# Decoder layer on eight cores: host-laid-out bias and mask vectors, one projection moved in PE's order, two buffers for the split x

## The diff under test

- The bias, mask and weight vectors that every partition needs (`v_b`, `l_b`, `tbw`, `mask`) are repeated 128 times by the host's layout, so that each partition loads its own row; before, all 128 partitions read the same bytes. The loads move as many bytes into SBUF as before.
- The load of the third piece (the second projection's weights) stands right behind the second, ahead of the first load of `v_b`; `qk_b` is loaded one place earlier.
- PE no longer runs the 8 calls of `keep_warm` before the second scores. The third projection of q and k (`qk_proj(2)`) runs ahead of the second scores instead of behind them.
- `x_hi` and `x_lo` have two buffers. The next group's x is split in step 5 instead of 7, and waits for the group before the last instead of the last.

```diff
-        x_hi, x_lo = sb("x_hi", [DC, T], F32R), sb("x_lo", [DC, T], F32R)
+        x_hi, x_lo = sb("x_hi", [2, DC, T], F32R), sb("x_lo", [2, DC, T], F32R)
...
-                sp.dma_start(mask_sb[:, :, :], mask[g].partition_broadcast(P)).then_inc(mk_loaded, 16)
+                sp.dma_start(mask_sb[:, :, :], mask[g]).then_inc(mk_loaded, 16)
...
-                sp.dma_start(vb_sb[:, u * D:(u + 1) * D], v_b[u * D:(u + 1) * D].partition_broadcast(P))\
-                  .then_inc(vb_loaded[u], 16)
+                sp.dma_start(vb_sb[:, u * D:(u + 1) * D], v_b[u]).then_inc(vb_loaded[u], 16)
...
             piece(0)
+            sp.dma_start(qkb_sb[:, :, :], qk_b).then_inc(qkb_loaded, 16)
             piece(1)
-            sp.dma_start(qkb_sb[:, :, :], qk_b).then_inc(qkb_loaded, 16)
+            piece(2)
             values_bias_in(0)
-            for i in range(2, 6):
+            for i in range(3, 6):
                 piece(i)
...
-            sp.dma_start(lb_sb[:, :], l_b.partition_broadcast(P)).then_inc(w_small, 16)
-            sp.dma_start(tbw_sb[:, :], tbw.partition_broadcast(P)).then_inc(w_small, 16)
+            sp.dma_start(lb_sb[:, :], l_b).then_inc(w_small, 16)
+            sp.dma_start(tbw_sb[:, :], tbw).then_inc(w_small, 16)
...
+            def qk_proj_early(i):
+                if i == 2:
+                    qk_proj(i)
+
+            def qk_proj_more(i):
+                if i != 2:
+                    qk_proj(i)
...
             def scores_self(i):
-
-                if i == 1:
-                    keep_warm(WARM_GAP)
                 pe.wait_ge(qk_evac, i + 1)
...
             for n in range(ALL_STEPS):
+                turn(qk_proj_early, n, 0)
                 turn(scores_self, n, 1)
...
-                turn(qk_proj, n, 0)
+                turn(qk_proj_more, n, 0)
...
-                act.wait_ge(qk_mm, past(STEPS * g))
-                act.wait_ge(v_mm, past(VU * g))
-                act.copy(x_hi[:, :, :], x_raw[:, :, :]).then_inc(xh_ready, 1)
+                act.wait_ge(qk_mm, past(STEPS * (g - 1)))
+                act.wait_ge(v_mm, past(VU * (g - 1)))
+                act.copy(x_hi[:, g % 2, :, :], x_raw[:, :, :]).then_inc(xh_ready, 1)
...
-                turn(next_x_part, n, 7, STEPS)
+                turn(next_x_part, n, 5, STEPS)
...
-                turn(next_x_rest, n, 7, STEPS)
+                turn(next_x_rest, n, 5, STEPS)
```

More of the change, by code:

```diff
@@ L387, in qk_proj @@
                                     [lambda c: wqk_hi[:, s, c, j, :], lambda c: wqk_lo[:, s, c, j, :]],
-                                    [lambda c: x_hi[:, c, :], lambda c: x_lo[:, c, :]])
+                                    [lambda c: x_hi[:, g % 2, c, :], lambda c: x_lo[:, g % 2, c, :]])
                 last.then_inc(qk_mm, 1)
+            def qk_proj_early(i):
[4 more added lines that the diff above has]
+                    qk_proj(i)
             def v_proj(n):
@@ L400, in v_proj @@
                     last = product3(v_bank(n)[:, b * D:(b + 1) * D],
-                                    [lambda c: x_hi[:, c, tok], lambda c: x_lo[:, c, tok]],
+                                    [lambda c: x_hi[:, g % 2, c, tok], lambda c: x_lo[:, g % 2, c, tok]],
                                     [lambda c: wv_hi[:, u, c, :], lambda c: wv_lo[:, u, c, :]])
@@ L763, in x_rest_first @@
                 dve.wait_ge(xh_ready, 1)
-                dve.tensor_tensor(x_lo[:, :, :], x_raw[:, :, :], x_hi[:, :, :].bitcast(F32), ALU.subtract)\
+                dve.tensor_tensor(x_lo[:, 0, :, :], x_raw[:, :, :], x_hi[:, 0, :, :].bitcast(F32), ALU.subtract)\
                    .then_inc(xl_ready, 1)
@@ L971, in next_x_rest @@
                 pool.wait_ge(xh_ready, g + 2)
-                pool.tensor_tensor(x_lo[:, :, :], x_raw[:, :, :], x_hi[:, :, :].bitcast(F32), ALU.subtract)\
+                h = (g + 1) % 2
+                pool.tensor_tensor(x_lo[:, h, :, :], x_raw[:, :, :], x_hi[:, h, :, :].bitcast(F32), ALU.subtract)\
                     .then_inc(xl_ready, 1)
@@ L1070 @@
         "delta": np.asarray(fside_BxS2_0).reshape(every, G, P).transpose(0, 2, 1),
-        "mask": np.asarray(mask_BxS2_ff1).reshape(every, G, P),
+        "mask": np.asarray(mask_BxS2_ff1).reshape(every, 1, G, P).repeat(P, axis=1),
     }
@@ L1075 @@
         "qk_b": np.stack([pair_bias(L0_attn_q_b), pair_bias(L0_attn_k_b)], 1),
-        "v_b": np.asarray(L0_attn_v_b).reshape(H * HD),
-        "l_b": np.asarray(L0_attn_l_b).reshape(D),
+        "v_b": np.asarray(L0_attn_v_b).reshape(VU, 1, D).repeat(P, axis=1),
+        "l_b": np.asarray(L0_attn_l_b).reshape(1, D).repeat(P, axis=0),
         "wq2": tiles(L0_xattn_Wq),
@@ L1081 @@
         "wo": tiles(wo),
-        "tbw": np.asarray(L0_xattn_time_bias_weight).reshape(1),
+        "tbw": np.asarray(L0_xattn_time_bias_weight).reshape(1, 1).repeat(P, axis=0),
         "ident": np.eye(P, dtype=np.float32),
```

## The computation

```python
x = _layernorm(x + _L0_attn_ref(x, ...))                     # 16 heads of 64, q/k/v with biases
x = _layernorm(x + _L0_xattn_ref(x, ctx_1024, ctx_1024,      # 16 query heads, 4 key heads of 16,
        fside_BxS2_0, mask_BxS2_ff1, ...))                   # time bias and mask added to scores
x = _layernorm(x + _L0_ffn_ref(x, L0_ffn_W_fc, L0_ffn_W_proj))   # square(relu), then 5 spike steps
...
q = jnp.einsum('bsd,hpd->bhsp', x, q_w) + q_b
k = jnp.einsum('bsd,hpd->bhsp', x, k_w) + k_b
v = jnp.einsum('bsd,hpd->bhsp', x, v_w) + v_b
scores = jnp.einsum('bhqp,bhkp->bhqk', q, k) / jnp.sqrt(jnp.float32(P))
attn = jax.nn.softmax(scores, axis=2)
...
scores = scores + time_bias[:, None, :, :]
scores = scores + (1.0 - mask[:, None, None, :].astype(scores.dtype)) * -1000000000.0
```

## The kernel as it stood

| | before |
|---|---|
| time, median of 3 runs (lowest to highest) | 312.97 us (311.62 to 312.98) |
| the profiled execution: its time, span of its slowest core | 314.08 us, 311.5 us |
| spans of the 8 cores | 304.8 to 311.5 us |
| busy share of the span: PE, ACT, DVE, POOL | 91%, 69%, 55%, 30% |
| chain that ended last, by engine | PE 73%, DVE 12%, ACT 7%, issue 3%, DMA 2% |
| DMA moved 0 to 6, 6 to 12, 12 to 20, 20 to 30 us | 139, 184, 217, 272 GB/s |
| share of that time in which the 16 DMA engines were busy | 0.68, 0.82, 0.94, 0.91 |
| granted TensorE clock in the same stretches | 1.00, 1.00, 0.79, 1.00 |
| vb_sb loads (128 KB), issue to landing, median | 7.8 us |

### Its profile

How to read it: one execution, slowest core, us unless ns; L and a number is a source line. 1 busy time by engine, 2 the same in 40 slices (tenths; PEclk the granted TensorE clock), 3 DMA queues, 4 the chain that set the end, 5 groups by cost and what they waited for, 6 DMA issues and landing times.

```text
span 311.5 us, 6915 instructions; the slowest of 8 cores (304.8 to 311.5 us)
## 1 busy us (share of the span) xinstructions
PE 282.6 (91%) x2360; PEld 243.5 (78%) x2360; DVE 171.5 (55%) x625; ACT 215.6 (69%) x817; POOL 93.6 (30%) x113
## 2 busy tenths in 40 slices
PE   8699999788999999999999999999988988996960
PEld 8698888577887977797888798989866776795950
DVE  2346566764344574463455744734466883765665
ACT  4568787486779866876977777669857758853640
POOL 1023152013225222222553033334340534651430
PEclk9899999997999999999999999999999998998895
DMA  6989621300000020000000100000000000000000
GB/s 114 241 177 335 209 72 49 93 11 2 0 2 1 20 75 29 1 2 0 2 18 3 67 2 2 1 3 0 2 1 2 0 35 2 1 2 34 3 34 34
DMA packets 8962, 13.10 MB, mean 42 GB/s; under 512 B 1888, under 2 KB 3424, under 8 KB 8928
## 3 DMA queue, kind: packets, MB, share of 16 engines
q1 hardware_dynamic: 8928, 12.67, 14.4%
HBM read 11.61 MB, written 1.05 MB: 41 GB/s over the span
## 4 chain that ended last, share of the span: by engine, by line
PE 73%; DVE 12%; ACT 7%; issue 3%; DMA 2%; POOL 1%; SPq 1%; DVEq 0%; ACTq 0%
PE bank_qk L351 18%; PE bank_y L356 13%; PE bank_hc L351 6%; PE bank_scores L415 6%; PE bank_hc L425 5%; PE bank_scores L356 5%; PE bank_pt L509 4%; PE bank_y L351 3%; PE bank_qk L485 3%; DMA pT<-in_weights 2%; ACT p_sb L681 2%; PE bank_pv L526 2%; DVE bn L776 2%; PE bank_pv L535 2%; DVE p_sb L879 2%
## 5 line engine op out<-in xcount | busy, mean ns | idle before, releaser
L979 POOL TENSOR_TENSOR vn<-v_sb,rsum 128x256 f32<-128x256 f32 x32 | 22.7, 710 | 133.9 <-DVE rsum L820 133.9
L681 ACT ACTIVATE p_sb<-p_sb,negmax 128x128 f32<-128x128 f32 x128 | 49.5, 389 | 7.0 <-DVE negmax L879 7.0
L631 ACT ACTIVATE e_sb<-bank_scores,negmax 128x128 f32<-128x128 f32 x128 | 45.4, 372 | 0.7 <-DVE negmax L814 0.5
L879 DVE CUSTOM_DVE_ANT_0 p_sb<-bank_scores,tbias 128x128 f32<-128x128 f32 x128 | 29.5, 287 | 26.5 <-PE bank_scores L356 22.5
L1011 POOL TENSOR_TENSOR h_lo<-h_sb,h_hi 128x256 fp32r<-128x256 f32 x32 | 26.3, 823 | 57.2 <-ACT h_hi L711 21.4
L1003 POOL TENSOR_TENSOR p_sb<-p_sb,rsum 128x512 f32<-128x512 f32 x32 | 33.3, 1039 | 13.8 <-DVE rsum L887 13.8
L814 DVE TENSOR_REDUCE negmax<-bank_scores 128x4 f32<-128x512 f32 x32 | 22.0, 689 | 12.4 <-PE bank_scores L415 12.1
L415 PE MATMUL bank_scores<-q_sb,k_sb 64*128 64x128 f32 x256 | 22.9, 297 | 5.1 <-ACT k_sb L622 3.3
L351 PE MATMUL bank_qk<-x_hi,wqk_lo 128*128 128x256 f32 x112 | 25.5, 309 | 1.6 <-DVE q_lo L869 1.0
L631 ACT ACTIVATION_READ_ACCUMULATOR e_sb<-bank_scores,negmax 128x1 f32 x128 | 26.9, 210 | 0.0
L415 PEld LDWEIGHTS bank_scores<-q_sb,k_sb 64*128 64x128 f32 x256 | 16.9, 186 | 12.0 <-issue 5.9
(11 more groups left out here) (174 smaller groups left out, 775.1 us busy)
## 6 DMA issues: line engine op xcount, KB each, us to landing
pT<-in_weights SPq DMA_DIRECT2D x5, 256.0 KB, 5.4
x_raw<-in_xT SPq DMA_DIRECT2D x4, 256.0 KB, 3.7
c_raw<-in_cT SPq DMA_DIRECT2D x4, 256.0 KB, 2.9
x<-in_weights SPq DMA_DIRECT2D x4, 256.0 KB, 4.6
x_res<-in_x SPq DMA_DIRECT2D x4, 256.0 KB, 2.7
out<-result SPq DMA_DIRECT2D x4, 256.0 KB, 2.0
y_sb<-in_weights SPq DMA_DIRECT2D x3, 256.0 KB, 5.7
vb_sb<-in_v_b SPq DMA_DIRECT2D x4, 128.0 KB, 7.8
```

Of the source, the lines that this page charges most:

```text
L631: last = act.activation(e_sb[:, i % 2, hh, b, :], SS[:, hh, b * P:(b + 1) * P], ACT.Exp, bias=negmax1[:, i % 2, n:n + 1], accum_out=sums1[ ...
L681: last = act.activation(p_sb[:, j % 2, h, :], p_sb[:, j % 2, h, :], ACT.Exp, scale=-1.0, bias=negmax2[:, j % 2, h:h + 1], accum_out=sums2[ ...
L879: last = dve.tensor_tensor_reduce(p_sb[:, j % 2, h, :], SS[:, h // 2, T + h % 2 * P:T + (h % 2 + 1) * P], tbias[:, g % 2, b, :], -1.0, LAR ...
L979: pool.tensor_tensor(vn[:, i % 2, :, :].rearrange("p b (h d) -> p b h d", h=2), v_sb[:, i // 2 % 2, :, i % 2 * P:(i % 2 + 1) * P].rearrang ...
```

## On the chip

New time over old: 0.9846, so faster.

| | before | after |
|---|---|---|
| time, median of 4 runs each on the same chip | 312.73 us | 307.65 us (307.50 to 307.97) |
| ratio of the times, with its 95% interval | | 0.9846 (0.9820 to 0.9872) |
| profiled execution: its time, span of its slowest core | 314.08 us, 311.5 us | 307.97 us, 305.5 us |
| spans of the 8 cores, lowest, middle, highest | 304.8, 308.5, 311.5 us | 301.3, 303.3, 305.5 us |
| PE busy, share of the span | 91% | 91% |

The changed kernel is 5.1 us (1.6%) faster.

A forecast was written before the change was run, and what follows sets the result against it. The prediction took PE, busy 91% of the span, to bound the kernel, with nearly all the gain in the first 20 us. Its sum was 312.97 - 5.0 - 0.6 + 0.5, about 307.9 us, range 305.3 to 310.8 us.

The forecast's parts named there:

- The load order and the layout together bring the third piece in time: Kernel start: third piece of weights, moved ahead of the first bias load, lands by about 7.5 us with the per-partition layout.
- 2.66 us of idle time before the first scores: Before the first scores: PE's hole while ScalarE waited for the third piece of weights; all 2.66 us were to go.
- 0.78 us of low clock: Second projection: its twelve products took 2.39 us at a lower clock, 1.61 us later; 0.78 us were to go.
- 2.79 us of products of ones: PE's products of ones in the first 20 us: all 2.79 us were to go.
- 0.8 and 0.4 us of new holes: Costs: some 0.8 us between first context product and output product, about 0.4 us where exponentials gate the second scores.
- 0.5 us given back by weights and ScalarE work that are asked for sooner: Kernel start: weights and ScalarE work needed five microseconds sooner; 0.5 us set against the gain.
- the forecast 15.4: First output product: should begin near 15.4 us instead of 20.40 us, 5.0 us earlier.
- 0.6 us from two x buffers: Second group: two x buffers take GpSimd's 1.28 us out of the chain; half counted, 0.6 us.
- the sum had 5.1: Whole kernel: 5.0 us from the start plus 0.6 from the x buffers, less 0.5 given back.
- The rival: Kernel start: third projection waits for late weights, PE stays at lower clock, 4.9 us more, about 315 us; slower 0.05.

## Review

### Why the prediction came out right, and where its sum was off

The measured 307.65 us is 0.26 us from the predicted 307.9, and the gain is where it was expected, in the first 20 us. Part of that closeness is luck: the first output product (the first product of the attention's output projection, which the sum was worked out to) came 1.2 us later than forecast, the prediction had set only 0.5 us against this, and something behind 61 us that no run isolates made up for it.

**The main cause.** All 128 partitions loaded the value bias by reading the same kilobyte. On most cores this slowed everything in flight through the 16 DMA engines, not that load alone: 184 GB/s from 6 to 12 us on the slowest core before, 307 on the slowest after, and between 6 and 10 us every slow core fell under 60 GB/s for at least one microsecond. With the vectors laid out per partition and nothing else changed, the kernel took 308.95 us, ratio 0.9824 (0.9766 to 0.9881), about the whole gain. With the four loads of the value bias alone put back to repeated reads in the changed kernel, four cores fell to 130 to 158 GB/s and were 1.2 to 2.3 us later at the first output product than the other four; that kernel took 310.31 us, ratio 0.9883, whose interval (0.9823 to 0.9943) overlaps the changed kernel's (0.9820 to 0.9872). Before, the third piece of weights (the second projection's) came late on five cores, ScalarE stood for it with the copy of the first projection behind it, and PE idled 2.66 us on the slowest core.

- *The load order and the layout together bring the third piece in time, by about 7.5 us.* Right: on the slowest core it was split from 7.69 us on, on all from 7.20 to 8.06. But the prediction named both causes in one breath, and they are not equal. The order alone gave 311.56 us, ratio 0.9934 (0.9896 to 0.9972); the third piece then came by 8.84 us on the slowest core, and the fourth and fifth were late in its place.
- *2.66 us of idle time before the first scores go.* Right: they begin 2.41 us earlier (9.63 against 12.04 us). The 0.25 us that lack are earlier pieces: the second was split from 6.60 us on here and from 5.18 on the slowest core before.
- *0.78 us of low clock go.* Right: the granted clock from 12 to 20 us was 0.79 before on the slowest core and is 1.00 on every core after. The Trainium skill, in "TensorE: Matmul & The Clock Gate", section "What's actually happening", says that the gate follows how busy the engine has been lately. The trace agrees: in the kernel before, the clock fell on four of the five cores whose third piece was late, and on none of the three others.
- *2.79 us of products of ones go, at a cost of 0.8 and 0.4 us of new holes.* Right in sum on five cores, but credited to the wrong part of the change. With the 0.78 us this makes 2.37 us between the first scores and the first output product; the slowest core before took 8.36 us there, and five cores of the changed kernel take 6.01 or 6.02, so 2.35 us less. But 0.84 of the 2.79 us were low clock: where the clock held, the same products took 1.95 us. The new order of PE's work is worth 0.8 us alone (6.8 us with the old order and weights on time, 6.0 with the new), and the cure of the traffic brings the rest. On the slowest core the price of the new holes was too low: it took 6.93 us, because ScalarE stood 1.05 us for the fifth piece ahead of the exponentials. Two other cores took 6.61 and 7.35 us.
- *0.5 us given back by weights and ScalarE work that are asked for sooner.* This is the term that was mis-sized. It came to 1.2 us on the slowest core, the 0.25 us of the earlier pieces and 0.9 us of the fifth: the first output product came at 16.56 us, not at the forecast 15.4, so 3.84 us earlier than before instead of 5.0.
- *0.6 us from two x buffers.* Right: GpSimd's 1.28 us left the chain, and the stretch that holds it shortened by 0.46 us on the slowest core (45.41 to 44.95). Between two kernels that differ by these buffers alone it shortened by some 0.65 us, from 45.39 to 45.48 us to 44.74 to 44.80, on the cores whose clock held.
- *What made up for it, which the prediction did not have.* 3.84 and 0.46 us are 4.3, where the sum had 5.1 and the medians differ by 5.1. The spans of the slowest cores differ by 6.0. The other 1.7 us lie between the first cross-attention scores and the end, 245.7 us before and 244.0 after. In the kernel before, the slowest core had a granted clock of 0.91 from 60 to 80 us. One core of the changed kernel with PE's old order had the same 0.91 there, and 245.7 us to the end, though its weights were on time; the other cores before took 242.5 to 244.1 us. So this dip does not follow from the late weights, and some 1.0 of the 1.7 us is only that the profiled execution before lay 1.35 us above its median and the one after 0.32. What is left, about 0.7 us, no run isolates.
- *The rival: the third projection waits, PE stays at the lower clock, 315 us.* The low clock was seen when PE's order was changed alone: 0.57 from 12 to 20 us on four cores, and the second scores came 6.42 us behind the first on the slowest core, where before it was 5.62. But its price was far too high: from the first scores to the first output product those four cores took 8.2 to 8.8 us against 8.4 before, not 4.9 us more. (10 us at 2.39 to 1.61 give 4.8 us, to be exact.) In the full change the clock did not fall, because the pieces were on time.

With only PE's order changed the kernel took 312.13 us, ratio 0.9932. Its gain and the layout's (0.9932 and 0.9824) would multiply to 0.9757, and the whole change measured 0.9846. They overlap, or the first is partly chance; the intervals don't decide that.

### What to carry to other kernels

- A load in which every partition reads the same bytes can cost far more than its own size. Where the start of a kernel waits for weights, compare the GB/s of the first stretches over all cores; if some are at half of the others with the same bytes to move, repeat small vectors in the layout and load them as rows.
- On eight cores, look at the spread of the first milestones before any sum: the slowest core sets the time, and most of what it loses at the start it still lacks at the end.
- Size filler work by its length at the clock that the cured kernel will have (here 1.95 us, not 2.79), and take off the waits that appear once it is gone (here 1.1 us).

### What the runs showed of the hardware that was not expected

- Repeated reads of one kilobyte by 128 partitions slow the traffic of a core as a whole, in some cores of an execution and not in others: 5 of 8 cores before (140 to 193 GB/s against 244 to 317), 5 of 8 with PE's order alone (150 to 173 GB/s), 4 of 8 with only `v_b` put back (130 to 158), 6 of 8 with the load order alone (125 to 166), and another set of cores each time. In the three runs with every vector laid out and the old order of PE's work, and in the changed kernel, no core was under 236 GB/s. Why a core falls into it was not settled.
- The slow traffic is a near stop of 1 to 3 us and not an even slowness: 27 to 28 GB/s from 5 to 8 us on the slowest core before and 326 from 9 to 10; with only `v_b` put back, 64, 29 and 75 GB/s from 7 to 10 us on core 4 and 243 in the next. Between 6 and 10 us all 20 slow cores of these four kernels were under 60 GB/s in at least one microsecond, and no other core of any profiled execution was under 130.
- On such a core the 16 DMA engines are not busier but often less busy: share 0.79 at 141 GB/s against 0.98 at 326 in the same execution. The Trainium skill says in "DMA: Bandwidth & Descriptors", section "Issuing engines are not separate DMA queues", that DMAs started by the scalar, sync or gpsimd engine run on the same 16 DMA engines and interleave. Here SP issued every load, so nothing shows this for other issuing engines; the trace agrees in so far as the late pieces are weights that have nothing to do with the bias but share its engines.
- Matmuls of ones that nobody reads may raise the clock: without them, and with the late weights left in, the mean granted clock from 12 to 20 us was 0.57 on four cores instead of 0.79. PE was busy all the same, with the third projection in their place: on core 2 the clock was 0.50 in each microsecond from 14 to 18, with PE busy throughout, where on core 5 before it was 0.50 from 14 to 16 and 1.00 from 17 on. But on core 2 it had fallen while PE still waited for the first scores, and on core 5 only behind them, so the ones are not shown to be the reason.
- The clock also fell later, on cores whose weights were on time: 0.91 from 40 to 60 us on core 7 of the changed kernel, which took 46.35 us for a stretch that the others did in 44.9.
